# Moving the second FFN's first token pair one to two slots earlier in a software-pipelined hybrid block

## What was changed

For the second FFN inside the turns (`ffn_b` of `old`), the work of pair 0 is placed earlier. TensorE does `gates` of pair 0 at the end of slot 7 (before: 8), `ups` of pair 0 at the end of slot 8 (9), `gates` of pair 1 at the end of slot 9 (10), and the transposes of pair 0's hidden tile (`hidden_t`) at the end of slot 11, ahead of the feature projection of slot 12 (before: behind that projection). ScalarE does the two tanh ahead of the features of slots 8 and 10 (9 and 11). VectorE does `hidden_gate` of pair 0 behind the mask of slot 8 (ahead of that of 9), `hidden_up` ahead of the mask of slot 9 (10), and the block scales and the division behind the mask of slot 9 (ahead of that of 10). All instructions and their operands stay.

```diff
@@ ScalarE, mixer_early
-                if turn.has_ffn_b and k in (9, 11):
-                    ffn_tanh(ffn_b, old, (k - 9) // 2)
+                if turn.has_ffn_b and k in (8, 10):
+                    ffn_tanh(ffn_b, old, (k - 8) // 2)
@@ VectorE, mixer_early
                 if k == 9:
-                    hidden_gate(ffn_b, old, 0)
-                if k == 10:
                     hidden_up(ffn_b, old, 0)
-                    hidden_scales(ffn_b, old, 0)
-                    hidden_divided(ffn_b, old, 0)
                 if k == 11:
                     hidden_scaled(ffn_b, old, 0)
@@ VectorE, mixer_rest
+                if k == 8:
+                    hidden_gate(ffn_b, old, 0)
                 if k == 13:
                     hidden_up(ffn_b, old, 1)
-                    hidden_scales(ffn_b, old, 1)
-                if k == 14:
-                    hidden_divided(ffn_b, old, 1)
+                if k in (9, 13):
+                    hidden_scales(ffn_b, old, (k - 9) // 4)
+                if k in (9, 14):
+                    hidden_divided(ffn_b, old, (k - 9) // 5)
@@ TensorE, mixer_rest
-                if k == 8:
+                if k == 7:
                     pe.wait_ge(b_t_done.sem, b_t_done.at(mid, 1))
                     pe.wait_ge(ffn_b.xt.sem, ffn_b.xt.at(old, 1))
                     pe.wait_ge(dt_pos_done.sem, dt_pos_done.at(mid, DT))
                     gates(ffn_b, old, 0)
+                if k == 8:
+                    ups(ffn_b, old, 0)
                 if k == 9:
-                    ups(ffn_b, old, 0)
-                if k == 10:
                     gates(ffn_b, old, 1)
+                if k == 11:
+                    hidden_t(ffn_b, old, 0)
                 if k == 12:
                     down(ffn_b, old, 0)
                     ups(ffn_b, old, 1)
@@ TensorE, body, second loop over k
                         if 0 < k < SLOTS - 2:
                             project(new, k + 2)
-                    if turn.has_ffn_b and k == 12:
-                        hidden_t(ffn_b, old, 0)
-                    if turn.has_new:
                         if k > 1:
                             context(new, k - 2, [0])
                         scores(new, k, [0])
```

## The program it belongs to

```python
x = x + attn_a(layernorm(x))   # 16 heads of 8, random-feature linear attention, causal
x = x + ffn(layernorm(x))
x = x + attn_b(layernorm(x))   # convolution, selective scan over 16 states, GLU
x = x + ffn(layernorm(x))

def ffn(x):                    # w_gate, w_up: 352x128, w_down: 128x352
    gate = fp4_linear(x, w_gate)
    y = fp4_linear(x, w_up)
    return fp4_linear(silu(gate) * y, w_down)

def fp4_linear(x, w):          # both sides rounded to FP4 in blocks of 16, then dequantized
    return einsum('bsk,nk->bsn', quant_dequant(x), quant_dequant(w))
```

## The kernel as it stood

| What | Value |
|---|---|
| time, median of 3 runs | 1404.43 us (1404.33 to 1406.21) |
| profiled execution: its own time, its span | 1404.43 us, 1402.6 us |
| mean granted TensorE clock | 0.911 |
| busy: TensorE, VectorE, ScalarE, GpSimd | 81%, 76%, 65%, 29% |
| second half of a middle turn, 486.5 to 492.6 us (slots 8 and 9): busy PE, DVE, ACT | 5.70, 3.77, 4.73 of 6.10 us |
| the same turn, 507 to 531 us (slot 12 into the next turn): busy PE, DVE, ACT | 20.52, 22.44, 16.04 of 24.00 us |

### Profiler output for the unedited kernel

The page is one execution under the profiler, slowest core; times in us unless marked ns, Lnnn a source line. Parts: engine busy times, 40 slices in busy tenths (PEclk is TensorE's granted clock), DMA queues, the critical chain, the costliest instruction groups (busy, mean ns, idle before and its releaser), DMA issues. The chain is left out here.

```text
span 1402.6 us, 17119 instructions
## 1 busy us (share of the span) xinstructions
PE 1130.2 (81%) x5421; PEld 623.9 (44%) x5421; DVE 1066.6 (76%) x1672; ACT 907.3 (65%) x1781; POOL 411.7 (29%) x349
## 2 busy tenths in 40 slices
PE   3875988898878987798888988798888987775865
PEld 1433444444544454444544455444544454433533
DVE  1755568877997799887997789877897788855654
ACT  3542679567785769566785769567785768447631
POOL 3010006520354006520354006520354005422641
PEclk8986899899999999999999999999999999886895
DMA  2000001100020102101120002100010002101100
GB/s 72 1 8 0 19 13 61 38 1 32 31 67 9 32 1 68 38 1 32 31 61 16 31 1 68 38 0 32 31 53 16 32 1 60 38 6 41 60 23 8
DMA packets 31401, 41.11 MB, mean 29 GB/s; under 512 B 4617, under 2 KB 14674, under 8 KB 31314
## 3 DMA queue, kind: packets, MB, share of 16 engines
q1 hardware_dynamic: 31314, 40.02, 9.2%
HBM read 37.65 MB, written 2.36 MB: 29 GB/s over the span
## 5 line engine op out<-in xcount | busy, mean ns | idle before, releaser
L611 POOL TENSOR_TENSOR read<-state,c_row 128x1024 f32<-128x1024 f32 x128 | 300.1, 2356 | 303.9 <-DVE state L1120 108.7
L1120 DVE TENSOR_TENSOR_SCAN state<-decay,bank 128x512 f32<-128x512 f32 x256 | 296.1, 1203 | 61.5 <-PE bank L1438 52.3
L1454 PE MATMUL bank<-read,ident 128*128 128x512 f32 x512 | 262.9, 643 | 1.1 <-POOL read L611 1.1
L1438 PE MATMUL bank<-ident,drive_by_token 128*128 128x128 f32 x1024 | 166.2, 299 | 111.3 <-DVE state L1120 96.3
L705 ACT ACTIVATE drive_by_token<-dtu_t,b_t 128x256 f32<-128x256 f32 x512 | 217.0, 497 | 7.2 <-PE bank L1438 7.1
L693 ACT ACTIVATE decay<-dt,neg_a 128x510 f32<-128x510 f32 x256 | 169.5, 712 | 65.8 <-DVE state L1120 65.7
L1438 PEld LDWEIGHTS bank<-ident,drive_by_token 128*128 128x128 f32 x1024 | 122.6, 151 | 177.3 <-issue 114.8
L1379 PE MATMUL bank<-znt,omega 128*128 128x512 f32 x256 | 144.8, 649 | 18.3 <-ACT sqf L684 18.3
L1130 DVE TENSOR_TENSOR s_sb<-bank,causal 128x512 f32<-128x512 f32 x128 | 87.9, 687 | 76.6 <-PE bank L1392 76.5
L681 ACT ACTIVATE expf<-bank,minus_s,root2s 128x512 f32<-128x512 f32 x128 | 99.5, 777 | 64.6 <-PE bank L1379 63.6
L1454 PEld LDWEIGHTS bank<-read,ident 128*128 128x128 f32 x512 | 99.3, 211 | 87.2 <-issue 81.5
(11 more groups left out here) (237 smaller groups left out, 1723.4 us busy)
## 6 DMA issues: line engine op xcount, KB each, us to landing
c_row<-c_rows SPq DMA_DIRECT2D x128, 256.0 KB, 3.1
xa<-x_dram SPq DMA_DIRECT2D x8, 256.0 KB, 3.7
out_dram<-x SPq DMA_DIRECT2D x8, 256.0 KB, 2.3
omega<-omega_t_dram SPq DMA_DIRECT2D x1, 512.0 KB
c_rows<-xdbl SPq DMA_DIRECT2D x8, 32.0 KB, 1.6
wqkv<-w_qkv_t_dram SPq DMA_DIRECT2D x1, 192.0 KB
state<-w_down_dram SPq DMA_DIRECT2D x1, 176.0 KB, 2.3
state<-w_gate_dram SPq DMA_DIRECT2D x1, 128.0 KB, 2.1
```

Of the source, the lines that this page charges most:

```text
L611: pool.tensor_tensor(read[:, s % STATE_BUFFERS], state[:, s % STATE_BUFFERS], c_row[:, s % C_BUFFERS].unsqueeze(1).broadcast_to([P, DT, TO ...
L1120: dve.tensor_tensor_scan(state[:, s % STATE_BUFFERS, c], decay[:, s % 2, c].rearrange("p b t -> p (b t)"), bank[:, DRIVE_BANK + c], 0.0, A ...
L1438: last = pe.transpose(bank[:, DRIVE_BANK + c, t * P:(t + 1) * P], by_token[:, s % DRIVES, t, c * P:(c + 1) * P], ident[:])
L1454: last = pe.matmul(bank[:, 6 + k], ident[:], read[:, s % STATE_BUFFERS, k], start=(s == 0), stop=(s == STATES - 1))
```

## Expected

Bounds: TensorE in slots 8 and 9, VectorE from slot 10 into the next turn. A 0.6 us lag plus 1.0 us at slot 12, in six turns, gave 10 us, cut to 7: 1411.5 us, range 1400 to 1418.

## Measured

Slower: a run takes 0.81% more time than it did.

The changed kernel takes 1417.53 us (median of 11 runs, 1408.89 to 1418.45), against 1404.43 us before (11 runs, 1401.92 to 1406.39): ratio 1.0081, 95% interval 1.0068 to 1.0094, so 11.4 us slower by the ratio and 13.1 us by the medians. The execution that was profiled took 1410.0 us and is one of the shortest of its kernel, so the traces are read for where the time goes, and the size is taken from the runs.

The account below looks back on a forecast made before the run.

Parts of the forecast that it names:

- TensorE is full in slots 8 and 9, so earlier matmuls delay the masks: Slot 9: 1.35 us of up matmuls ahead of its scores, plus 0.2 us idling, delay its mask about 1.5 us.
- The up product leaves VectorE's full stretch and returns 0.88 us: Slot 9: up product pulled ahead of its mask, out of VectorE's full stretch from slot 10, 0.88 us less there.
- The projection behind the wait for the hidden tile costs 1.0 us: Slot 12: projection 14 follows the wait for the hidden tile; scores of slots 12 and 13 come 1.0 us later.
- The sum of 10 us, cut to 7 because some would be absorbed: All six turns: 1.6 us each, 10 us together; some may be absorbed later, so 7 us was taken.
- The way to the other side: Slot 9: TensorE's early work fits gaps, its mask keeps time; 0.8 us won in six turns, 1399.6 us; chance 0.20.

## Looking back

### Why the prediction was right in direction and mechanism, and where its sizes were off

The main cause: the change moves TensorE work of the second FFN to places where TensorE's in-order queue holds up the attention's scores, and VectorE, which has next to no slack behind it (busy 12.15 of 12.50 us in slots 10 to 12, 22.44 of 24.00 us from there into the next turn), carries that delay on. Like for like, the two moves cost 9.02 - 7.53 = 1.49 us in slots 6 to 8 (both with the same time at the lower clock: a mean of 0.77 over the 7.53 us and of 0.81 over the 9.02 us) and 3.35 - 2.52 = 0.83 us in slots 11 to 12 (both at the full clock), and the earlier up product gives back 7.08 - 6.16 = 0.92 us: 1.40 us in each of six turns, 8.4 us. Apart, they were measured: everything but the move of the hidden transposes made the kernel 3.8 us slower (ratio 1.0027), the move of the transposes alone 8.7 us (1.0062). Together that is 12.5 us, beside 11.4 us (1.0081) for the whole change.

- **TensorE is full in slots 8 and 9, so earlier matmuls delay the masks: right in the total.** The prediction had 1.5 us for the mask of slot 9, as 1.35 us of up matmuls and 0.2 us of idling. Measured were 1.49 us, with 0.27 us of idling before the gate matmuls. One detail was off: the delay is already there at the mask of slot 8, since the gate matmuls now precede the scores of that slot. Ahead of slot 9 the up matmuls only take the place that the gate matmuls had, and slots 8 to 9 take 4.00 us before and after. With TensorE's gate and up matmuls moved and nothing else, the kernel took 1412.47 us, 0.52% more than before, and showed the same 1.49 us.
- **The up product leaves VectorE's full stretch and returns 0.88 us: right.** Slots 9 to 10 became 0.92 us shorter, and stayed as long as before where only TensorE's matmuls were moved.
- **The projection behind the wait for the hidden tile costs 1.0 us: right in kind, low in effect.** At the full clock the stretch from mask 11 to mask 12 grew by 0.83 us. TensorE reaches the transposes earlier, but VectorE finishes the hidden tile no earlier (504.91 us in the turn that was followed, against 504.45 before), so that TensorE idles 1.88 us there and 1.37 us before. The prediction treated a wait as time and nothing more. In the traces the longer wait also meets a lower clock. The stretch ran at the lower clock in none of 6 turns where TensorE had idled 0.81 to 0.91 us, in 3 of 12 behind 1.37 us, in 7 of 12 behind 1.87 to 1.97 us and in all 6 behind 2.91 us: with the transposes moved alone, TensorE idled 2.91 us, the stretch ran at a mean granted clock of 0.66 and took 4.97 us instead of 2.52, and all six turns took 4.89 us or more there. In the changed kernel three turns of six in one trace and four in another took 4.94 to 4.98 us. The kernel before had the lower clock there in two turns of six, at 3.85 and 3.95 us.
- **The sum of 10 us, cut to 7 because some would be absorbed: the step that failed.** 11.4 us were measured (13.1 by the medians). Nothing in the order of the work absorbs the lag: the slots from 12 to 15 take 11.92 us before and 11.93 after (most common lengths), and from the mask of slot 15 to the first mask of the next turn both kernels take the same time where the lower clock falls at the same places (85.46 us before and 85.42 after in the turn behind the one that was followed, where it came about 29 and 42 us behind that mask in both). What looks like absorption in a single pair of traces goes with the clock. Near the end of one turn the kernel before had a window at a granted clock of 0.72 that the changed kernel passed at 1.00, and its lag shrank there by 1.78 us; in slots 6 to 12 it is the changed kernel that meets the lower clock more often. The sum without the discount, 1.6 us in each turn, is near the 1.40 us that the traces show like for like. What the prediction lacked is a term for the clock, and its 7 us came out at little more than half of what was measured.
- **The way to the other side (TensorE's early work fits into gaps, 1399.6 us) did not happen.** It needed slack on TensorE ahead of mask 9. The window of slots 8 and 9 went from 5.70 to 6.10 us of TensorE work in 6.10 us.

TensorE has two granted clocks in these traces, 1.2 and 2.4 GHz (a share of 0.5 and 1.0), and around slot 12 the low one comes behind a wait of the engine, the more often the longer the wait, as counted above. The Trainium skill (TensorE: Matmul & The Clock Gate, section What's actually happening) names the same two levels and says that the throttled one is the default, which activity releases; the trace agrees, with the projection at 1.92 us behind the wait of 2.91 us and 1.02 us at the full clock. The Trainium skill (PSUM — Partial Sum Buffer, section Engine vs sequencer instructions) says that matmuls start and complete in program order; the trace agrees, since in the changed kernel ScalarE had read the last projection out of its bank by 502.64 us, while the next projection started at 505.68 us, behind the transposes that waited for VectorE.

What stays open is the split of the part beyond 8.4 us. It lies between 3.0 us (by the ratio) and 4.7 us (by the medians). The lower clock in slots 11 to 12 is a part of it. By an estimate from the turns counted, it cost 1.59 us (4.94 - 3.35) in three or four turns of the changed kernel and 1.33 to 1.43 us (3.85 and 3.95, less 2.52) in two turns of the kernel before, which leaves 2.0 to 3.6 us. Other stretches move both ways with the clock: the traces that were compared differ by 12.7 us in slots 6 to 15 and by 5.6 us as a whole, and two executions of the changed kernel were 6.5 us apart. One or two traces of a kernel do not give the average of where the lower clock falls, and no run here held the clock fixed.

### What to carry to other kernels

In a pipeline of in-order engines, "earlier" is free only where the engine that is to do the work early has slack in that place: check the window there, not its share of the span. An instruction that waits for another engine should stand behind the independent work that can fill the wait, above all on TensorE, where a longer wait cost twice here: by itself, and through a slower clock that came behind it more often. Issuing a consumer earlier gains nothing while the instruction that makes its input keeps its place. And a lag that meets an engine with no slack up to the end of a stage should be multiplied by the number of stages and not discounted, unless a row shows the slack that would absorb it.

### What the runs showed of the hardware

Executions of one unchanged program ended up to 9.6 us apart (1408.89 to 1418.45 us for the changed kernel). Two executions that were traced differed by 6.5 us, all of it from early turns; over one window there (480.0 to 486.5 us) one had TensorE at a granted clock of 0.50 and the other at 0.74. The lower clock came behind waits for VectorE of only 1.4 to 2.9 us, in a stretch where TensorE was busy for most of the time (10.60 of 12.50 us in the kernel before), and more often behind the longer ones. Stretches came out in discrete lengths (2.52, 3.35 and about 4.94 us for slots 11 to 12), by the order of the work and by the clock: comparing two traces turn by turn and pairing the equal lengths separates the two, which their spans do not.
